# The last gate's logits from eight further columns of the linear attention's value and output products

### What does this kernel compute?

```python
def causal_linear_attn(q, k, v, eps=1e-3):
    q = jax.nn.relu(q) + eps
    k = jax.nn.relu(k) + eps
    k_cum = jnp.cumsum(k, axis=2)
    ctx = jnp.cumsum(k[..., :, None] * v[..., None, :], axis=2)
    d_inv = 1.0 / jnp.einsum('bhnd,bhnd->bhn', q, k_cum)
    return jnp.einsum('bhnd,bhnde,bhn->bhne', q, ctx, d_inv)

def _ln_t(v, eps=1e-05):
    m = jnp.mean(v, axis=-1, keepdims=True)
    s = jnp.var(v, axis=-1, keepdims=True)
    return (v - m) / jnp.sqrt(s + eps)

# layer 3: q, k, v = split(x @ Wq), split(x @ Wk), split(x @ Wv), and out @ Wo + bo
t = t + _L3_attn_ref(_ln_t(t), Wq, Wk, Wv, Wo, bo)
# its experts: logits = x @ Ws + bs; routes = argmax(softmax(logits));
# out = prob_max * (gelu(x @ W1[route] + b1) @ W2[route] + b2)
t = t + _L3_ffn_ref(_ln_t(t), Ws, bs, W1, b1, W2, b2)
```

### What does the change do?

The gate's weights, less their mean over the channels, become eight more columns of the value weights, and multiplied by the output weights eight more columns of those; both are made in the first stage. The value product then holds each token's logits of the tokens that come in (normalised, so VectorE multiplies them by the standard deviation, a second power on GpSimd), and the output product those of what the attention adds. VectorE adds the two, and for each four tiles the bias's part; it then scales by the new reciprocal deviation. The turned rows, the gate's product and their two copies on ScalarE are gone. Choosing, counting, placing and scattering come four slots earlier, and the loop ends four slots earlier. Output products of the second tile go to another PSUM bank, and several waits are changed for it. The same columns are made for the second gate but not read.

```diff
+                    nc.tensor.matmul(ps[:, 7, 384:384 + E2], consts["ones"][:], gate2[:], start=True, stop=True)
+                    nc.tensor.matmul(ps[:, 7, 384 + E2:384 + E2 + E3], consts["ones"][:], gate3[:], start=True,
+                                     stop=True).then_inc(bias_turned, 1)
+                    nc.tensor.transpose(ps[:, 4, 0:128], given["wo"][2][:, 0:128], consts["ident"][:])
+                    nc.tensor.transpose(ps[:, 4, 128:256], given["o_bias"][:, 1, :], consts["ident"][:])\
+                        .then_inc(bias_turned, 1)
+
+                def project_gates():
+                    pe.wait_ge(bias_taken, 1)
+                    pe.wait_ge(rest_taken, 1)
+                    nc.tensor.matmul(ps[:, 4, 256:256 + E2], given["raw"][:, 4, :], given["wv"][1][:, 128:128 + E2],
+                                     start=True, stop=True)
+                    for i in range(2):
+                        mm = nc.tensor.matmul(ps[:, 4, 288 + i * E3:288 + (i + 1) * E3], rest[:, i, :],
+                                              given["wv"][2][:, 128:128 + E3], start=True, stop=True)
+                    mm.then_inc(gates_projected, 1)
...
+                    for i, at, gate_weight in ((1, 384, given["gate2"]), (2, 384 + E2, given["gate3"])):
+                        wide = gate_weight.shape[1]
+                        last = nc.vector.scalar_tensor_tensor(
+                            out=given["wv"][i][:, 128:128 + wide], in0=ps[:, 7, at:at + wide], scalar=-1.0 / C,
+                            in1=gate_weight[:], op0=ALU.mult, op1=ALU.add)
+                    last.then_inc(bias_taken, 1)
+
+                def take_gates():
+                    dve.wait_ge(gates_projected, 1)
+                    nc.vector.tensor_copy(given["wo"][1][:, 128:128 + E2], ps[:, 4, 256:256 + E2])
+                    nc.vector.tensor_copy(given["wo"][2][:, 128:128 + E3], ps[:, 4, 288:288 + E3])
+                    nc.vector.tensor_copy(given["bias_gated"][:], ps[:, 4, 288 + E3:288 + 2 * E3])
...
+    GATED = C + E3
+    LATER = 13
...
+        def out_part(a):
+
+            return ps[:, TURN, 0:GATED] if a else ps[:, MISC, 2 * GATED:3 * GATED]
+
+        SLOTS = range(-6, 4 * GROUPS + LATER)
...
+                def root(n, from_, above, out, measured, added, done):
                     pool.wait_ge(measured, n + 1)
-                    nc.gpsimd.tensor_scalar(out[:, n % 2], from_[:, n % 2, :, 1], LN_EPS, None, ALU.add)\
+                    nc.gpsimd.tensor_scalar(above[:, n % 2], from_[:, n % 2, :, 1], LN_EPS, None, ALU.add)\
                         .then_inc(added, 1)
                     pool.wait_ge(added, n + 1)
-                    nc.gpsimd.tensor_tensor(out[:, n % 2], out[:, n % 2], power[:], ALU.pow).then_inc(done, 1)
+                    nc.gpsimd.tensor_tensor(out[:, n % 4], above[:, n % 2], power[:, 0], ALU.pow).then_inc(done, 1)
...
                     if not odd and runs(n + 3):
-                        root(n + 3, spread_in, rstd_in, spread_in_ready, eps_in_added, rstd_in_ready)
+                        root(n + 3, spread_in, raised_in, rstd_in, spread_in_ready, eps_in_added, rstd_in_ready)
+                        nc.gpsimd.tensor_tensor(std_in[:, (n + 3) % 4], raised_in[:, (n + 3) % 2], power[:, 1],
+                                                ALU.pow).then_inc(std_in_ready, 1)
                     if odd and runs(n - 3):
-                        root(n - 3, spread, rstd, spread_ready, eps_added, rstd_ready)
+                        root(n - 3, spread, raised, rstd, spread_ready, eps_added, rstd_ready)
                     if odd and runs(n + 2):
                         add_bias(n + 2)
-                    if 0 <= s - 17 < TILES:
-                        scatter(s - 17)
+                    if 0 <= s - LATER < TILES:
+                        scatter(s - LATER)
...
                 def turn_in(n):
                     pe.wait_ge(in_normed, n + 1)
-                    if n >= 7:
-                        pe.wait_ge(rowsT_ready, n - 6)
-                    if n >= 8:
-                        pe.wait_ge(logits_taken, n - 7)
                     if n >= 1:
                         pe.wait_ge(in_ready, n)
                     if n >= 5:
                         pe.wait_ge(normedT_ready, n - 4)
+                        pe.wait_ge(tokens_ready, n - 4)
...
+                    if n >= 7:
+                        pe.wait_ge(counts_read, (n - 7) // 2 + 1)
                     for a in range(2):
-                        mm = nc.tensor.matmul(ps[:, MISC, a * 128:(a + 1) * 128],
+                        mm = nc.tensor.matmul(ps[:, MISC, a * GATED:(a + 1) * GATED],
                                               xf[:, n * N + a * 128:n * N + (a + 1) * 128], w["v"][:],
...
                     pe.wait_ge(normed_ready, n + 1)
                     if n >= 1:
                         pe.wait_ge(normedT_ready, n)
-                    if n >= 3:
-                        pe.wait_ge(rowsT_ready, n - 2)
-                    if n >= 4:
-                        pe.wait_ge(logits_taken, n - 3)
+                        pe.wait_ge(tokens_ready, n)
+                    pe.wait_ge(in_ready, min(n + 4, IMAGES))
                     for a in range(2):
                         mm = nc.tensor.transpose(ps[:, TURN, a * 128:(a + 1) * 128], normed[:, a], ident)
                     mm.then_inc(normed_turned, 1)
 
                 def project_out(n):
                     pe.wait_ge(normedT_ready, n + 1)
+                    pe.wait_ge(in_ready, min(n + 5, IMAGES))
                     pe.wait_ge(vaug_ready, min(n + 3, IMAGES))
-                    if n >= 6:
-                        pe.wait_ge(counts_read, (n - 6) // 2 + 1)
+                    if n >= 4:
+                        pe.wait_ge(counts_read, (n - 4) // 2 + 1)
                     if n >= 1:
                         pe.wait_ge(tokens_ready, n)
                     for a in range(2):
-                        mm = nc.tensor.matmul(ps[:, MISC, N + a * 128:N + (a + 1) * 128], normedT[:, a, :], w["o"][:],
-                                              start=True, stop=True)
+                        mm = nc.tensor.matmul(out_part(a), normedT[:, a, :], w["o"][:], start=True, stop=True)
                     mm.then_inc(out_projected, 1)
-
-                def turn_rows(n):
-                    pe.wait_ge(rows_ready, n + 1)
-                    pe.wait_ge(normedT_ready, min(n + 3, IMAGES))
-                    pe.wait_ge(in_ready, min(n + 7, IMAGES))
-                    if n >= 1:
-                        pe.wait_ge(rowsT_ready, n)
-                    if n >= 2:
-                        pe.wait_ge(logits_taken, n - 1)
-                    for a in range(2):
-                        mm = nc.tensor.transpose(ps[:, TURN, a * 128:(a + 1) * 128], rows[:, 2 * n + a, 0:C], ident)
-                    mm.then_inc(rows_turned, 1)
-
-                def gate_logits(n):
-                    pe.wait_ge(rowsT_ready, n + 1)
-                    pe.wait_ge(normedT_ready, min(n + 4, IMAGES))
-                    if n >= 1:
-                        pe.wait_ge(logits_taken, n)
-                    for a in range(2):
-                        mm = nc.tensor.matmul(ps[:, TURN, N + a * E3:N + (a + 1) * E3],
-                                              rowsT[:, n % 2, a * 128:(a + 1) * 128], gate[:, :], start=True,
-                                              stop=True)
-                    mm.then_inc(logits_done, 1)
 
                 def count(g):
 
                     pe.wait_ge(chosen_ready, g + 1)
                     if g == 0:
                         pe.wait_ge(counts_cast, 1)
-                    pe.wait_ge(vaug_ready, min(2 * g + 9, IMAGES))
-                    pe.wait_ge(tokens_ready, min(2 * g + 6, IMAGES))
+                    pe.wait_ge(vaug_ready, min(2 * g + 7, IMAGES))
+                    pe.wait_ge(tokens_ready, min(2 * g + 4, IMAGES))
                     own = chosen[:, g % 2]
                     wide = TOGETHER * E3
                     nc.tensor.matmul(ps[:, MISC, 0:wide], before16[:], own.rearrange("p t e -> p (t e)"), start=True,
@@ -1305,21 +1330,17 @@
                     if not odd:
                         if runs(n + 1):
                             project(n + 1)
+                        if runs(n - 2):
+                            turn_normed(n - 2)
                         if runs(n + 2):
                             turn_in(n + 2)
-                        if runs(n - 2):
-                            turn_normed(n - 2)
-                        if s % 4 == 0 and 0 <= s // 4 - 4 < GROUPS:
-                            count(s // 4 - 4)
+                        if s % 4 == 0 and 0 <= s // 4 - 3 < GROUPS:
+                            count(s // 4 - 3)
                     else:
                         if runs(n - 2):
                             project_out(n - 2)
                         if runs(n + 1):
                             project_v(n + 1)
```

(112 more changed lines are left out.)

23 lines of the change are left out of this document (8 added, 15 removed).

### Where does the old version spend its time?

One profiled execution on the slowest core, in us unless ns is written; L12 is line 12 of the kernel. 1 busy time (PEld: TensorE's weight loads), 2 busy tenths in 40 slices (PEclk: granted clock), 3 DMA queues, 4 the chain that ended last, 5 costly groups with the idle time before them and its releaser, 6 DMA issues. The chain is left out here.

```text
span 855.8 us, 21228 instructions
## 1 busy us (share of the span) xinstructions
PE 688.9 (80%) x7171; PEld 520.7 (61%) x7173; DVE 608.9 (71%) x1632; ACT 416.5 (49%) x831; POOL 427.4 (50%) x566
## 2 busy tenths in 40 slices
PE   1588899999999999997736988774999888359994
PEld 0254566666666666665635888643666666359992
DVE  4773578788867777875697888767467776647764
ACT  1543556566655555442354666520766656034442
POOL 0445012222238887888306777602655777715551
PEclk9989899999999999999657999995999999569995
DMA  7900000000000000000001222504300000122216
GB/s 211 330 29 2 2 3 2 4 3 2 3 3 3 9 16 16 15 15 27 19 1 40 55 53 55 44 4 137 90 2 2 14 21 20 58 62 72 62 47 196
DMA packets 42316, 37.39 MB, mean 44 GB/s; under 512 B 8947, under 2 KB 34536, under 8 KB 42212
## 3 DMA queue, kind: packets, MB, share of 16 engines
q1 hardware_dynamic: 35300, 24.55, 10.0%
q0 software_dynamic: 4800, 9.40, 5.0%
q10 hardware_dynamic: 2112, 2.10, 0.8%
HBM read 26.76 MB, written 9.46 MB: 42 GB/s over the span
## 5 line engine op out<-in xcount | busy, mean ns | idle before, releaser
L872 DVE TENSOR_REDUCE attend_negmax<-ps 128x4 f32<-128x1024 f32 (+1 forms) x128 | 139.6, 1091 | 85.4 <-PE ps L676 84.5
L819 ACT ACTIVATE attend_prob<-ps 128x1024 f32<-128x1024 f32 (+1 forms) x128 | 110.9, 866 | 139.8 <-PE ps L686 139.8
L676 PE MATMUL ps<-attend_key,attend_query 32*128 32x256 f32 (+2 forms) x1024 | 126.7, 364 | 13.0 <-DVE attend_negmax L872 11.9
L686 PE MATMUL ps<-attend_query,attend_key 32*128 32x256 f32 (+2 forms) x1024 | 126.5, 363 | 1.1 <-ACT attend_prob L819 1.0
L676 PEld LDWEIGHTS ps<-attend_key,attend_query 32*128 32x128 f32 x1024 | 80.5, 186 | 54.3 <-issue 46.1
L1867 POOL DMA_INDIRECT sums_xs<-table,sums_source x79 | 76.7, 971 | 56.8 <-DVE sums_source L1800 33.0
L686 PEld LDWEIGHTS ps<-attend_query,attend_key 32*128 32x128 f32 x1024 | 89.1, 186 | 2.3 <-issue 2.2
L1585 PE MATMUL ps<-sums_xT,sums_own 128*128 128x128 f32 x632 | 83.6, 279 | 0.0
L1585 PEld LDWEIGHTS ps<-sums_xT,sums_own 128*128 128x128 f32 x632 | 78.1, 195 | 0.0
L612 POOL TENSOR_SCALAR attend_rstd<-attend_spread 128x2 f32<-128x2 f32 x32 | 7.6, 237 | 132.8 <-DVE attend_spread L927 132.8
L1928 ACT ACTIVATE sums_hidden<-ps 128x512 f32<-128x512 f32 x79 | 47.2, 598 | 33.9 <-PE ps L1585 33.8
(11 more groups left out here) (346 smaller groups left out, 1609.8 us busy)
## 6 DMA issues: line engine op xcount, KB each, us to landing
attend_query<-attend_negmaxT SPq DMA_DIRECT2D x512, 0.5 KB
w<-in_L_ffn_w SPq DMA_DIRECT2D x1, 4096.0 KB, 27.9
expert_xs<-slots SPq DMA_DIRECT2D x39, 64.5 KB, 1.9
x<-in_x ACTq DMA_DIRECT2D x4, 512.0 KB, 7.6
table<-rows SPq DMA_DIRECT2D x16, 128.0 KB
experts<-in_L_ffn_W SPq DMA_DIRECT2D x1, 2048.0 KB, 8.7
experts<-in_L_ffn_W SPq DMA_DIRECT2D x4, 512.0 KB, 9.7
rows<-outputs SPq DMA_DIRECT2D x8, 256.0 KB, 5.1
```

The source lines that it names most:

```text
L676: return nc.tensor.matmul(ps[:, SCORE + i, at:at + width], query[rows, n % 3, odd, a * 128:(a + 1) * 128], key[rows, n % 3, odd, from_:fro ...
L686: return nc.tensor.matmul(ps[:, KEY_SCORE + i, at:at + width], key[rows, n % 3, odd, b * 128:(b + 1) * 128], query[rows, n % 3, odd, from_ ...
L819: nc.scalar.activation(of_pair(t // 4, t % 4)[:, :, 0:wide], ps[:, KEY_SCORE:KEY_SCORE + 2, 0:wide], ACT.Exp).then_inc(prob_ready, 1)
L872: last = nc.vector.tensor_reduce(out=negmax[:, s % 2, 0:4].rearrange("p (a r) -> p r a", a=2), in_=ps[:, SCORE:SCORE + 2, 0:2 * width].rea ...
```

### How long did it take before?

| what | value |
|---|---|
| time, median of 3 (lowest, highest) | 856.77 us (856.73, 858.72) |
| profiled execution: its own time, span | 857.57 us, 855.8 us |
| TensorE matmul, busy share of the span | 80% |
| VectorE, busy share | 71% |
| GpSimd, busy share | 50% |
| ScalarE, busy share | 49% |

### What happened to the run time?

New time over old: 1.0051, so slower.

| what | before | changed |
|---|---|---|
| time, median (lowest, highest) | 856.59 us (854.90, 858.72), 7 runs | 861.99 us (858.61, 862.99), 7 runs |
| ratio, 95% interval | | 1.0051 (1.0031 to 1.0071) |
| profiled execution: its own time, span | 857.57, 855.8 us | 858.61, 856.3 us |
| first score of the attention starts (first stage is over) | 70.2 us | 72.0 us |
| loop: start of the first mask to start of the last | 600.5 to 721.7: 121.2 us | 598.7 to 726.3: 127.6 us |

The changed kernel is slower by 0.5%, 4.4 us of 856.6. The profiled execution is the shortest of its seven, so the ratio and not the two spans tells the size. One more thing hides the size there: from the first score to the first mask, where both kernels have the same work, the trace of before took 530.3 us and this one 526.8.

The account below looks back on a forecast made before the run. GpSimd was taken as the fullest engine late in the linear attention, 13.29 of 15 us busy, its scatters filling the tail. Terms -5.1 - 1.5 + 2.8 + 0.5 = -3.3 us from 856.8 gave 853.5 us, range 848.5 to 858.5.

Parts of the forecast that it names:

- The first stage gets small matmuls and copies: 0.5 us.: First stage: making the further columns adds small matmuls and copies, counted as 0.5 us longer.
- Four scatters move into the loop: 5.1 us off the end.: Tail after the last mask: four scatters fewer, at 1.27 us each, take 5.1 us off the end.
- The new chain of choice does not end later.: Tail: the choice loses a turning, a product and two copies, gains two short VectorE operations; no size given.
- Where no scatter runs I count 1.5 us of gain: Loop images without scatters: TensorE loses turned rows and gate's product, matmuls alone 0.6 us per image; 1.5 us gained.
- About seven images lengthen by some 0.4 us each: 2.8 us.: Loop images with scatters: GpSimd is full and gains a 0.71 us power per image; 2.8 us lost.
- The way to the other side: Loop from slot 13: VectorE held up 1.1 us in nine images, 9.9 against 6.6 gained; 860.6 us; slower by over 0.3%: 0.18.

### Why was the prediction wrong?

The forecast was 853.5 us, faster; measured was a ratio of 1.0051 (1.0031 to 1.0071), 4.4 us slower. The main cause of this outcome is what the change adds to the first stage, the making of the columns. With that part alone in the kernel before, and nothing reading the columns, the kernel had a ratio of 1.0047 (1.0032 to 1.0062), that is 4.0 us (2.7 to 5.3). The rest of the change, in the linear attention, was to save 3.8 us and saved nothing: it costs in the loop about what it saves in the tail. It nets 0.4 us by the two ratios, good to about 2 us, and 1.9 by the traces (6.4 more in the loop, 4.5 less behind it). So two terms failed by about as much, the first stage by 3.5 us and the loop by 4 to 5.

- **"The first stage gets small matmuls and copies: 0.5 us."** This step failed: 0.5 us forecast, and 4.0 us measured in the time of the run that has this part alone. The stage is a chain of eight steps, one for each pair of images, and TensorE is in it. In that run's trace its new products stand 1.34 us ahead of the third pair, at a granted clock of 0.50, and at the sixth pair it waited 1.22 us for VectorE's part of the columns. From the first to the last of GpSimd's eight sums the kernel before took 14.80 us, at 2.07 us a step, and 15.93 us in a second trace without the columns, where the clock rose 5 us later. With the columns, two traces gave 15.92 and 16.06 us, where the clock had reached its upper level by about 50 us, and four gave 18.14 to 18.46 us, where it did so after 54.5 us. The changed kernel's own trace is one of the short ones, and belongs to the shortest of its seven executions. Adding up busy times does not show this; where the products stand in the order, and at which clock, does. At a like clock the chain grew by 1.1 to 2.5 us. What makes up the rest of the 4.0 is open, and so is whether the columns put the rise of the clock off; how the loss divides between the two places was read from the traces only, no run took one of them out.

- **"Four scatters move into the loop: 5.1 us off the end."** The size was right for the scatters and too large for the stage. From the last mask to the last scatter it went from 27.8 to 22.5 us, 5.3 less. The first load of the last stage came only 4.5 us sooner behind the last mask, since the eight blank tiles, written once the last group has its places, became the last to land. With the columns kept and the schedule put back, it was 33.1 us against 29.0.

- **"The new chain of choice does not end later."** It did not, yet it did not gain as much as the scatters: the blank writes that wait for it started 21.0 us behind the last mask before (742.63 - 721.66) and 18.1 us in the changed kernel (744.37 - 726.30).

- **"Where no scatter runs I count 1.5 us of gain", from the turned rows and the gate's product.** There was none. The image ahead of the first choice took 8.33 us before and 8.32 after. TensorE was busy for 6.87 us of it before and 6.69 after, and did not pace the loop. In the traces the pace is set by a ring through GpSimd's mask and root, VectorE's rows, measurements and copy, and ScalarE's keys and scores.

- **"About seven images lengthen by some 0.4 us each: 2.8 us."** The kind was right and the size was not. The loop grew by 6.4 us, 121.2 to 127.6, where the forecast's two terms for it, this one and the gain of 1.5, came to 1.3. With the columns and the old schedule it was 124.2: 3.1 us for the columns and 3.3 for the shift, good to about 1 us, since the unchanged attention's loop took 121.2 us in one trace and 122.3 in another. In that run an image with a choice is 0.44 us longer, as long as the two further linked operations take ahead of VectorE's copy. One without is 0.6 us longer, and here GpSimd is full, as the forecast said: it was busy for 7.63 us of 8.19, and with its second power left out such images fell from 8.2 to 7.6 us, while those with a choice stayed at 10.3. The 3.3 us for the shift go, by the traces, with one more group's choice inside the loop and scatters beside it two images earlier; some 0.8 us of them are one image of 9.03 us that took 8.2 in the other traces.

- **The way to the other side** had the fuller GpSimd hold up VectorE in every image, 860.6 us. Its time is close to what was measured, but largely by luck. It had 0.5 us for the first stage, as the forecast did, and made up for that with 1.1 us in each of nine images, where GpSimd's second power costs 0.6 us in those without a choice and nothing in those with one. In the latter the order on VectorE held the loop up: with the choice moved behind the copy, so that no operation of it holds up the ring, the changed kernel had a ratio of 0.9934 (0.9912 to 0.9956), while its first score was as late as ever, at 74.1 us.

That run and its twin show what the forecast missed in the loop. With the same move the kernel before reached 848.15 us, a ratio of 0.9910 (0.9877 to 0.9943): 7.7 us for the place of three small operations. The choice stood on the ring in both kernels, and the change lengthened it.

### What carries over to other kernels?

Cost small additions to a set-up stage by where they stand in the order of the engine that paces it: seven products, 2 us of work at the lower clock, and a wait of 1.2 us came with 4.0 us here, as much as the rest of the change was meant to save. Where the clock rises at another moment in each execution, compare such a stage over several traces: one trace with the columns looked 1.3 us longer than the kernel before, another 3.7. Work taken out of a tail into a loop is paid for in the loop when the engines of its ring have no room; here 4.1 us came off the end for 3.3 in the loop. Before an engine is relieved, follow the ring from one image to the next, and put what it does not need, like a choice that TensorE reads two slots later, behind the operation that others wait for.

### What did the runs show of the hardware?

- A short GpSimd operation ahead of an indirect DMA did not free its time: 0.19 us in place of 0.69, and a gap of 0.61 us in place of 0.17 in front of the scatter; it was the same in all six places of the loop.
- VectorE's 128x32 operations with both inputs in SBUF ran at 0.18 and 0.19 us in the first half microsecond beside a scatter, and the next, 0.52 us behind its start, stood 1.81 us, over the scatter's end and the whole mask behind it. With the choice behind the copy of queries and keys, the same operation took 0.21 us.
- TensorE was busy for 4.9 to 5.2 of the 6 us from 44 to 50 us in all eight traces, and its granted clock still rose from the lower to the upper level at another time in each: at 48.8 and 54.0 us in the two kernels whose first stage is the one of before, and at 49.4, 50.3, 54.6, 54.8, 57.3 and 57.6 us in the six that also make the columns there (estimates from the granted clock of stretches of 1 us). Within either group the instructions ahead of the rise are the same.
